# A graph kernel: the product x W1 inside the edge counting, degrees from a column of ones, inverse degrees on rows and sums

### What does this kernel compute?

```python
x = layernorm(x + L0(x)); x = layernorm(x + L1(x)); x = layernorm(x + L2(x)); x = layernorm(x + L3(x))

def gcn_conv(x, edge_index, W, b):            # in L0, 1250 nodes, 512 features, 20000 edges
    deg = segment_sum(ones, dst) + 1.0
    inv = rsqrt(deg)
    h = x @ W
    agg = segment_sum(h[src] * (inv[src] * inv[dst])[:, None], dst)
    return agg + h * (inv * inv)[:, None] + b

h = relu(gcn_conv(x, edge_index, W1, b1))
h = relu(gcn_conv(h, edge_index, W2, b2))
h = gru(h, ...)                               # 1250 dependent steps
return h @ W_fc + b_fc
```

### What does the change do?

The product x W1 moves into the counting loop: in each of 12 passes over two windows, half of the four products of one 125-row tile stand ahead of each window (a tile is `i * NT // H1`, so two of the ten are computed twice), with the columns of x staged by ScalarE. The one-hot source block gets a column of ones, so that row 125 of the last row tile holds the degrees, and ten one-column products turn them. The matrix keeps plain counts and the diagonal; the inverse roots are put on the rows of h W (ScalarE) and on the columns of the sums (VectorE, then bias and ReLU on ScalarE). The counts are stored in five strips of 250 columns as windows finish. VectorE copies both spread rows ahead of the last two diagonal blocks.

```diff
+        e_col = big[:, tail:tail + 3 * ET].rearrange("p (a t) -> p a t", a=3)
+        x_stage = big[:, tail + 7 * ET:tail + 7 * ET + KT * NP].rearrange("p (k n) -> p k n", k=KT)
 # SyncE
-            sp.wait_ge(s("win_counts"), NW)
-            for h in range(2):
-                half = slice(5 * h, 5 * h + 5)
-                sp.dma_start(tiles(d_cnt[half]), adj_v[0:NP, half]).then_inc(s(f"cnt_out{h}"), 16)
+            for q in range(NW // 5):
+                sp.wait_ge(s("win_counts"), 5 * q + 5)
+                columns = slice(5 * q * WD, (5 * q + 5) * WD)
+                sp.dma_start(tiles(d_cnt)[:, :, columns], adj_v[0:NP, :, columns]).then_inc(s(f"cnt_out{5 * q // (NW - 5)}"), 16)
 # GpSimd
+            pool.memset(src_hot[:, :, N:N + 1], 1.0).then_inc(s("const"), 1)
+            pool.memset(src_hot[:, :, N + 1:HOT], 0.0).then_inc(s("const"), 1)
 # TensorE
+            def h1_half(i, u):
+                if u == 0:
+                    pe.wait_ge(s("x_staged"), i + 1)
+                    pe.wait_ge(s("h1_stored"), i + 1)
+                for k in range(2 * u, 2 * u + 2):
+                    m = mm(psum[0:NP, 4], x_stage[:, k], wslot(0)[:, k], start=(k == 0), stop=(k == KT - 1), skip_group_check=True)
+                if u == 1:
+                    m.then_inc(s("h1_done"), 1)
...
-            with pe.Fori(0, NW // 2) as i:
+            pe.wait_ge(s("w1_in"), 16)
+            with pe.Fori(0, H1) as i:
                 for u in range(2):
+                    h1_half(i, u)
                     window(2 * i + u, u)
...
             pe.wait_ge(s("win_counts"), NW)
-            for c, (n0, n1) in enumerate(NCH):
-                for t in range(NT):
-                    m = mm(psum[:, 4 + c, 0:n1 - n0], ones[0:NP], adj_v[0:NP, t, n0:n1], start=(t == 0), stop=(t == NT - 1))
-                m.then_inc(s("deg"), 1)
-            for t in range(NT):
-                m = mm(psum[0:NP, 7, t:t + 1], inv_row[0:1, t * NP:(t + 1) * NP], ones[0:1, 0:1], start=True, stop=True, skip_group_check=True)
-            rows_product("h1", 0, r1, wslot(0), before=inv_everywhere)
-            pe.wait_ge(s("h1_stored"), NT)
-            pe.wait_ge(s("norm"), NT)
-            agg_cols("conv1", 4, hn, adj_v)
+            for t in range(NT):
+                m = mm(psum[0:NP, 7, t:t + 1], adj_v[:, NT - 1, t * NP:(t + 1) * NP], ident[:, NP:NP + 1], start=True, stop=True, skip_group_check=True)
+            m.then_inc(s("deg"), 1)
+            for b, (name, column) in enumerate((("invdeg_col_ready", invdeg_col), ("inv_col_ready", inv_col))):
+                pe.wait_ge(s(name), 1)
+                for t in range(NT):
+                    m = mm(psum[:, 4 - 4 * b + t // 4, (t % 4) * NP:(t % 4 + 1) * NP], column[0:NP, t:t + 1].to_broadcast([NP, P]), ident[0:NP, 0:NP],
+                           start=True, stop=True, skip_group_check=True)
+                m.then_inc(s("inv_rows"), 1)
+            pe.wait_ge(s("invdeg_ready"), 1)
+            agg_cols("conv1", 4, hn, adj_v, "scaled", first=lambda t: (pe.wait_ge(s("h1_scaled"), t + 1), pe.wait_ge(s("loops"), t + 1)))
 # ScalarE
+            act.wait_ge(s("xcols_in"), 16)
+            stage(0)
+            with act.Fori(0, H1) as i:
+                take_window(2 * i, 0)
+                act.wait_ge(s("h1_done"), i + 1)
+                nc.scalar.copy(hn[0:NP, bass.ds(i * NT // H1, 1)].rearrange("p t n -> p (t n)"), psum[0:NP, 4]).then_inc(s("h1_stored"), 1)
+                stage((i + 1) % H1)
+                take_window(2 * i + 1, 1)
...
+            for t in range(NT):
+                nc.scalar.activation(hn[0:NP, t], hn[0:NP, t], ACT.Copy, scale=inv_col[0:NP, t:t + 1]).then_inc(s("h1_scaled"), 1)
-            take_cols("conv1", 4, r2, ACT.Relu, b1c)
+            shift_cols("conv1", r2, b1c)
 # VectorE
-                        v.tensor_scalar(src_hot[0:EP, h], iota16[0:EP], e_src[0:EP, bass.ds(column, 1)], None, ALU.is_equal)
+                        v.tensor_scalar(src_hot[0:EP, h, 0:N], iota16[0:EP, 0:N], e_src[0:EP, bass.ds(column, 1)], None, ALU.is_equal)
...
+            dve.wait_ge(s("cnt_out0"), 64)
+            add_loops(0, NT - 2)
+            for b, row_of in enumerate((invdeg_row, inv_row)):
+                dve.wait_ge(s("inv_rows"), b + 1)
+                for c in range(3):
+                    n0, n1 = 4 * NP * c, min(4 * NP * (c + 1), N)
+                    link(v.tensor_copy(row_of[:, n0:n1], psum[:, 4 - 4 * b + c, 0:n1 - n0]))
+                dve.sem_inc(s(("invdeg_ready", "inv_rows_read")[b]), 1)
+            dve.wait_ge(s("cnt_out1"), 16)
+            add_loops(NT - 2, NT)
...
+            scale_cols("conv1", 4, r2, 0, 12)
...
-                    v.tensor_copy(wt_v[0:NP, d, 4 * q * NP:4 * q * NP + width], psum[0:NP, n % 4, 0:width]).then_inc(s("tr_stored"), 1)
+                    v.scalar_tensor_tensor(out=wt_v[0:NP, d, 4 * q * NP:4 * q * NP + width], in0=psum[0:NP, n % 4, 0:width], scalar=inv_col[0:NP, d:d + 1],
+                                           in1=inv_row[0:NP, 4 * q * NP:4 * q * NP + width], op0=ALU.mult, op1=ALU.mult).then_inc(s("tr_stored"), 1)
+            scale_cols("conv2", 0, r1, 0, 4)
...
+            scale_cols("conv2", 0, r1, 4, 6)
...
             for g in range(2):
                 link(v.tensor_copy(ws[:, 0:WSLOT], whh[g]))
                 split(g, ws[:, 0:WSLOT])
+                scale_cols("conv2", 0, r1, 6 + 2 * g, 8 + 2 * g)
+            scale_cols("conv2", 0, r1, 10, 12)
```

More of the change, by code:

```diff
@@ L52 @@
 COPIES = 16
+H1 = NW // 2
 def layout(nc, io):
@@ L120, in layout @@
         e_int = hn_f[:, 750:1250].bitcast(I32).rearrange("p (a h e) -> p a h e", a=2, h=2)
-        e_col = hn_f[:, 1250:1250 + 3 * ET].rearrange("p (a t) -> p a t", a=3)
+        e_col = big[:, tail:tail + 3 * ET].rearrange("p (a t) -> p a t", a=3)
         e_src, e_dst, e_w = e_col[:, 0], e_col[:, 1], e_col[:, 2]
-        w_part = hn_f[:, 1730:2370].rearrange("p (t a) -> p t a", a=4)
+        w_part = big[:, tail + 3 * ET:tail + 7 * ET].rearrange("p (t a) -> p t a", a=4)
         w_bf = hn_f[:, 2370:2450].bitcast(BF16)
@@ L250, in _ @@
             sp.dma_start(invdeg_row, d_invdeg).then_inc(s("invdeg_in"), 16)
-            sp.wait_ge(s("cnt_out0"), 16)
+            sp.wait_ge(s("cnt_out0"), 64)
             sp.wait_ge(s("cnt_out1"), 16)
@@ L354, in rows_product, with agg_cols @@
                     m.then_inc(s(f"{name}_done"), 1)
-            def agg_cols(name, bank0, rows, mat):
+            def agg_cols(name, bank0, rows, mat, read="stored", first=None):
                 i = 0
@@ L360, in agg_cols @@
                     for n0, n1 in NCH:
-                        o = out_rows(i, bank0, None, f"{name}_stored")
+                        o = out_rows(i, bank0, None, f"{name}_{read}")
                         for t in range(NT):
+                            if first and i == 0:
+                                first(t)
                             m = mm(o[:, 0:n1 - n0], rows[0:NP, t, f * P:(f + 1) * P], mat[0:NP, t, n0:n1],
@@ L375, in turn @@
                 m.then_inc(s(f"{name}_turn"), 1)
-            pe.wait_ge(s("const"), 9)
+            pe.wait_ge(s("const"), 11)
             pe.wait_ge(s("plan"), 1)
@@ L415, in window @@
                 m.then_inc(s("win_done"), 1)
-            with pe.Fori(0, NW // 2) as i:
+            pe.wait_ge(s("w1_in"), 16)
+            with pe.Fori(0, H1) as i:
                 for u in range(2):
+                    h1_half(i, u)
                     window(2 * i + u, u)
-            for w in range(NW // 2 * 2, NW):
+            for w in range(2 * H1, NW):
                 window(w, w % 2)
             pe.wait_ge(s("win_counts"), NW)
-            for c, (n0, n1) in enumerate(NCH):
-                for t in range(NT):
-                    m = mm(psum[:, 4 + c, 0:n1 - n0], ones[0:NP], adj_v[0:NP, t, n0:n1], start=(t == 0), stop=(t == NT - 1))
-                m.then_inc(s("deg"), 1)
@@ L428, in _ @@
[L428 to L433, removed]
-            for t in range(NT):
-                m = mm(psum[0:NP, 7, t:t + 1], inv_row[0:1, t * NP:(t + 1) * NP], ones[0:1, 0:1], start=True, stop=True, skip_group_check=True)
[L436 to L441, removed]
-                    for t in range(NT):
-                        m = mm(psum[:, 4 + t // 4, (t % 4) * NP:(t % 4 + 1) * NP], inv_col[0:NP, t:t + 1].to_broadcast([NP, P]), ident[0:NP, 0:NP],
-                               start=True, stop=True, skip_group_check=True)
-                    m.then_inc(s("inv_rows"), 1)
@@ L447, in _ @@
-            rows_product("h1", 0, r1, wslot(0), before=inv_everywhere)
-            pe.wait_ge(s("h1_stored"), NT)
-            pe.wait_ge(s("norm"), NT)
-            agg_cols("conv1", 4, hn, adj_v)
+            for t in range(NT):
+                m = mm(psum[0:NP, 7, t:t + 1], adj_v[:, NT - 1, t * NP:(t + 1) * NP], ident[:, NP:NP + 1], start=True, stop=True, skip_group_check=True)
+            m.then_inc(s("deg"), 1)
+            pe.wait_ge(s("win_read"), NW + 2)
```

(67 more changed lines are left out.)

### Where does the old version spend its time?

One profiled execution on the slowest core, in us unless ns is written; L12 is line 12 of the kernel. 1 busy time (PEld: TensorE's weight loads), 2 busy tenths in 40 slices (PEclk: granted clock), 3 DMA queues, 4 the chain that ended last, 5 costly groups with the idle time before them and its releaser, 6 DMA issues.

```text
span 5025.8 us, 335766 instructions
## 1 busy us (share of the span) xinstructions
PE 4893.7 (97%) x131794; PEld 4218.9 (84%) x131795; DVE 2881.4 (57%) x16350; ACT 1950.6 (39%) x15372; POOL 841.4 (17%) x5071
## 2 busy tenths in 40 slices
PE   7889999999999999999999999999999999999989
PEld 7765569999999999999999999999999445555554
DVE  6551346666666666666666666666666625445551
ACT  0110025555555555555555555555555001122110
POOL 0000002222222222222222222222222000000000
PEclk9999999999999999999999999999999999999989
DMA  1011210000000000000000000000000100011011
GB/s 62 0 67 67 99 49 0 0 0 0 0 0 0 0 0 0 0 0 0 0 0 0 0 0 0 0 0 0 0 0 0 60 17 20 18 36 37 25 50 41
DMA packets 28932, 81.11 MB, mean 16 GB/s; under 512 B 1594, under 2 KB 1834, under 8 KB 28858
## 3 DMA queue, kind: packets, MB, share of 16 engines
q1 hardware_dynamic: 28858, 80.03, 4.3%
HBM read 58.08 MB, written 21.95 MB: 16 GB/s over the span
## 4 chain that ended last, share of the span: by engine, by line
PE 94%; DVE 2%; issue 2%; DVEq 1%; ACT 0%; POOL 0%; DMA 0%; ACTq 0%; SPq 0%; POOLq 0%
PE psum L495 63%; PE psum L567 8%; PE psum L363 5%; PE psum L353 4%; PE psum L579 4%; PE psum L411 3%; PE psum L476 2%; PE psum L553 2%; PE psum L643 2%; DVE r L880 1%; PE psum L426 0%; PE psum L458 0%; DVEq L875 0%; DVE r L879 0%; DVE stat L813 0%
## 5 line engine op out<-in xcount | busy, mean ns | idle before, releaser
L495 PE MATMUL psum<-h,r 128*128 128x16 f16 (+1 forms) x80000 | 3008.5, 181 | 9.6 <-ACT psum L707 4.5
L495 PEld LDWEIGHTS psum<-h,r 128*128 128x128 f16 x80000 | 2639.5, 96 | 11.0 <-DVEq L993 5.2
L495 PE MATMUL psum<-h,hn 128*128 128x16 f16 (+1 forms) x40000 | 2124.3, 177 | 0.0
L495 PEld LDWEIGHTS psum<-h,hn 128*128 128x128 f16 x40000 | 1591.5, 96 | 0.0
L999 DVE TENSOR_TENSOR_SCAN psum<-mul_rz,psum 128x6 f32<-128x6 f32 x5000 | 854.3, 171 | 536.7 <-PE psum L495 488.1
L707 ACT COPY psum<-big 128x2 f32 (+1 forms) x7506 | 1003.3, 163 | 0.0
L315 POOL TENSOR_TENSOR upd_add<-upd,signs 128x4 f32<-128x4 f32 x2500 | 499.3, 200 | 2542.0 <-DVE upd L1018 1779.2
L720 ACT ACTIVATE mul_n<-psum 128x2 f32<-128x2 f32 x2500 | 433.7, 173 | 1123.2 <-DVE psum L999 1123.1
L1018 DVE TENSOR_TENSOR_SCAN upd<-upd_mul,upd_add 128x8 f32<-128x8 f32 x2500 | 418.1, 167 | 300.4 <-ACT upd_mul L725 300.4
L729 ACT ACTIVATE upd_add<-psum 128x2 f32<-128x2 f32 x2500 | 433.1, 173 | 297.5 <-DVE psum L1005 297.5
L1014 DVE TENSOR_TENSOR_SCAN h<-upd_mul,upd_add 128x8 f16<-128x8 f32 x2500 | 425.8, 170 | 169.2 <-POOL upd_add L315 4.4
(11 more groups left out here) (224 smaller groups left out, 2532.7 us busy)
## 6 DMA issues: line engine op xcount, KB each, us to landing
ws<-in_Wl SPq DMA_DIRECT2D x9, 1024.0 KB, 5.4
ws<-in_Wr SPq DMA_DIRECT2D x9, 1024.0 KB, 7.6
edge_counts<-adj SPq DMA_DIRECT2D x2, 3051.8 KB
edge_weights<-big SPq DMA_DIRECT2D x1, 6103.5 KB
adj_rows<-big SPq DMA_DIRECT2D x1, 6103.5 KB
adj<-adj_rows SPq DMA_DIRECT2D x1, 6103.5 KB
big<-edge_counts SPq DMA_DIRECT2D x1, 6103.5 KB
adj<-edge_weights SPq DMA_DIRECT2D x1, 6103.5 KB
```

Of the source, the lines that this page charges most:

```text
L495: m = mm(places, whh16[g][:, part, 2 * kc + k, (2 * c + j) * P:(2 * c + j + 1) * P], state.unsqueeze(1).broadcast_to([P, COPIES, 2 - part] ...
```

### How long did it take before?

| what | value |
|---|---|
| time, median of 3 runs (range) | 5030.59 us (5028.41 to 5030.91) |
| time of the profiled execution; its span | 5028.03 us; 5025.8 us |
| TensorE matmul busy | 4893.7 us (97%) |
| VectorE, ScalarE, GpSimd busy | 57%, 39%, 17% |
| TensorE granted clock, 0 to 150 us, 150 to 300 us, 300 to 350 us | 0.99, 0.91, 0.97 |
| TensorE matmul busy in the same stretches | 117.33, 122.84, 46.88 us |
| chain of waits, whole span: TensorE's share | 94% |
| chain of waits by line: L411 (counting), L426 (degrees), L353 (x W1, h W2 and like products) | 3%, 0%, 4% |

### Faster or slower?

Run time went down by 1.3%.

| what | before | after |
|---|---|---|
| time, median (range) | 5030.75 us (5028.41 to 5036.87) | 4962.79 us (4961.24 to 4970.15) |
| ratio after / before, 95% interval | | 0.9866 (0.9849 to 0.9883): 68 us less |
| span of the profiled execution | 5025.8 us | 4960.2 us |
| last window of the counting closed | 309.69 us | 303.44 us |
| first aggregation starts | 374.10 us | 313.56 us |

The last four rows are read from the timelines of both kernels. Of the 65.6 us between the two spans, 58.3 us are there when the GRU starts: 60.5 us at the first aggregation, less 2.3 us that are lost between it and the GRU. The other 7.3 us lie behind the GRU's start.

A forecast was written before the change was run, and what follows sets the result against it. TensorE was taken to bound the stretch from the counting to the first aggregation. Gain 51 us, less 17 for halves in the counting and 2 for small costs, gave 32 us gained: 4998 us, range 4976 to 5020.

The forecast's parts named there:

- the small terms: Loop's wait for x and W1, 1 us; extra VectorE step before each eviction, weight reductions between, 1 us.
- The path behind the counting: Counting to first aggregation: degree sums and x W1 leave TensorE's path, 9 us instead of 63.5; about 51 us gained.
- a lower clock at the aggregation's start: First aggregation: TensorE, partly idle before it, may start it at a lower granted clock; 3 us added.
- The last strip of counts: End of the counting: strip copied out before the last two diagonal blocks should be just in time.
- The price in the counting: Counting: 24 halves of x W1, 1.81 us each, fill gaps of 1.58 us; 0.7 us each past the gap, 17 us.
- the start waits 1 us: Start of the counting loop: its wait for x and W1 may cost 1 us.
- The strongest other way: Counting: bounds read after products, halves cost 43.5 us; start waits 10, late strip and clock 12; 5045 us; slower 0.05.

### Why the time fell by more than was forecast

The main cause of the faster kernel is that x W1 was moved into the counting. With that product alone put back behind the counting, the first aggregation started at 359.56 us instead of 313.56, 46.0 us later: 36.6 us for the product itself with its start, and 9.4 us because the counting without it took longer. The time was then 5017.76 us, 47 to 55 us above the two medians of the changed kernel (4970.34 and 4962.79) and 14 us below the kernel before (5031.47). The rest of the change, degrees from the column of ones and the inverse roots on rows and sums, carries the other 12.3 of the 58.3 us by which the GRU starts earlier. The forecast was 4998 us, 32 us gained; 68 were measured. Of the 36 us between, 24 are the counting, which the forecast had 18 us longer and which became 6 us shorter; 3 are the path behind it, 7 lie behind the GRU's start, and the rest is in the small terms and in the difference between medians and traces.

- **The path behind the counting.** Forecast: 9 us from the counting to the first aggregation instead of 63.5, and 3 us for a lower clock at the aggregation's start. It was 9.25 us. The granted clock fell to 0.82 in just these 9 us (the product that spreads the inverse degrees over all partitions took 4.09 us, the like one behind it 2.40), but the aggregation itself took 84.15 us, after 84.22 before: the 3 us were not lost there. The last strip of counts came in time, as forecast: with VectorE made to wait for it first, the aggregation started 5.8 us later. Right within 3 us.
- **The price in the counting: the step that failed.** Forecast: x W1 goes into the counting in 24 halves of 1.81 us, one ahead of each window; each takes 0.7 us more than the stand it fills (the time in which TensorE had nothing to multiply between windows), 17 us in all, and the start waits 1 us; so the counting 18 us longer. It became 6.25 us shorter, 303.44 us at its last window after 309.69. The term was mis-sized, and its sign is the other way. From one window's closing product to the next one's first block, summed over the 24 stands, it became 49.1 us after 44.6: 4.6 us, 0.2 per half and not 0.7. The opening product of a window follows the half without idle time, so nothing was left of the 1.15 us in such a stand for which the profile shows no wait and in which the program reads the window's bounds. The start cost 0.2 us (the counting's first block at 18.71 us after 18.53).
- **What the forecast put at nothing: the clock that comes back.** The granted clock of the kernel before was 0.91 between 150 and 300 us, on record ahead of the forecast, which made nothing of it. In the changed kernel it was 1.00, and from first block to closing product the windows after the first took 195.0 us instead of 205.5. With the kernel before filled by one product of 0.9 us per window, and nothing else changed, the clock from 60 to 280 us went to 1.00, the gaps between windows grew by 1.3 us in all, and the windows after the first took 204.6 us instead of 213.9, opening to closing product. These 9.3 us are what the stands had cost beyond their own length: behind some of them the clock stood at 0.50 for some microseconds, with 22 matmuls in one instead of 32. An estimate from the clock gives the same: 0.98 for 80 us and 0.91 for 140 us are some 28 us at the lower level, and with 22 of 32 matmuls done in them 9 us are lost.
- **The wait for VectorE's first block.** A second extra product per window, beside the first, made the gaps 7.5 us longer and the windows 7.3 us shorter, 6.2 of them at the head of the window, where TensorE would have waited for VectorE. So x W1, 43 us by the forecast's own price, went into the counting for less than nothing.
- **The small terms.** Forecast: 1 us lost between the first aggregation and the GRU. It was 2.3 us: the turned matrix took 16.05 us instead of 14.47, and the input product waited 1.36 us instead of 0.70 for its last sum.
- **Behind the GRU's start.** Forecast: nothing. The first traces differ by 7.3 us there. A second trace of the same changed kernel gave the GRU's 3 us again (3194.2 us after 3193.5, against 3197.1 before) and not the later layers' 4, which therefore need not belong to the change. Edits far ahead of the GRU moved it by more than 3 us: with four products added ahead of the counting it took 3207.8 us, and with x W1 alone put back 3189.6. Why is not shown, and so the cause of the 3 us stays open.
- **The strongest other way,** bounds read only after the products and every half at its full price, did not happen: the opening product of a filled window has no idle time ahead of it.

The Trainium skill bears on the clock: its page "TensorE: Matmul & The Clock Gate", in "What's actually happening", says that "the default state is throttled, and activity releases the throttle", with 1.2 and 2.4 GHz as the two levels. The traces agree on the levels, 0.50 and 1.00 in the microseconds behind a stand, and on the filled stands, 1.00 from 60 to 280 us; at the stand shown above the clock fell not while TensorE was nearly idle, from 176 to 178 us, but after a further microsecond of work. The same page, in "Architectural detail", gives TensorE a queue of 64 instructions. That its sequencer goes on to the bounds while queued products run is an inference from this; the trace shows the outcome, no idle time ahead of the opening product, and not the queue.

### What carries over to other kernels?

A granted clock of 0.91 in a stretch that TensorE bounds was 9 us to be had here: look for the stands ahead of the low stretches, and price their filling with what the clock gives back. Independent work put into such stands can shorten the loop it is put into; a probe with products whose result is thrown away shows this in one run, before any data is moved. Judge such a probe by the trace of its stretch: here such an edit gained 8.2 us in the counting while the far later GRU loop took 12.6 us longer.

### What did the runs show of the hardware that was not expected?

- Stands of 1.3 to 1.8 us between windows, with TensorE otherwise busy, were enough to bring the clock down to 0.50 behind some of them; one product of 0.9 us in each kept it at 1.00 from 60 to 280 us, with 0.93 behind.
- With four more products early in TensorE's program, run once, the GRU loop took 3207.8 us instead of 3197.1; with the same four in the loop over windows it took 3209.8, with two 3195.8, one trace each. Why is open. The Trainium skill, "Runtime: NRT & Kernel Launch", "Instruction fetch mechanics", says that a taken branch to a page that is no longer held makes the engine fetch it anew; the profile gives the instruction queue 57 packets in the kernel before and in both slower ones, so no run here shows such a fetch in each step.
